# Row maxima of causal attention: the diagonal 128x128 blocks gathered into tiles of their own, copied by ScalarE, masked by GpSimd and reduced by VectorE from SBUF

**Trace summary.** The page is one execution under the profiler, slowest core; times in us unless marked ns, Lnnn a source line. Parts: engine busy times, 40 slices in busy tenths (PEclk is TensorE's granted clock), DMA queues, the critical chain, the costliest instruction groups (busy, mean ns, idle before and its releaser), DMA issues.

```text
span 2027.5 us, 47741 instructions
## 1 busy us (share of the span) xinstructions
PE 1857.9 (92%) x17942; PEld 1062.8 (52%) x17942; DVE 1633.4 (81%) x4447; ACT 1080.6 (53%) x1417; POOL 820.2 (40%) x825
## 2 busy tenths in 40 slices
PE   5687889999999999999999999999989999999996
PEld 2233434455445454545454445444535888887773
DVE  7898899988988988898889888988886476654566
ACT  1466665655656566556556655655546554444431
POOL 1012134424323433343334344323244288776653
PEclk7689999999999999999999999999989999999998
DMA  4335601202021202121112111112112566885797
GB/s 135 105 112 170 226 5 56 70 17 81 17 54 46 78 23 65 33 70 38 49 36 62 38 49 49 48 38 65 46 46 81 145 104 132 173 148 97 182 250 225
DMA packets 109664, 175.67 MB, mean 87 GB/s; under 512 B 14577, under 2 KB 80377, under 8 KB 108289
## 3 DMA queue, kind: packets, MB, share of 16 engines
q1 hardware_dynamic: 82656, 136.37, 22.6%
q0 software_dynamic: 26592, 36.00, 9.8%
q10 hardware_dynamic: 192, 0.26, 0.1%
HBM read 76.43 MB, written 70.44 MB: 72 GB/s over the span
## 4 chain that ended last, share of the span: by engine, by line
PE 48%; DVE 32%; issue 5%; ACT 4%; DMA 4%; SPq 3%; POOL 3%; POOLq 0%; ACTq 0%; DVEq 0%
PE bank L1802 10%; DVE bank L1241 8%; PE bank L1834 6%; DVE max_part L1235 6%; PE misc L1788 5%; PE bank L1765 5%; PE bank L1741 4%; PE bank L1854 4%; PE bank L1845 3%; ACT arena L1038 3%; PE pv L1788 3%; PE bank L1715 2%; PE bank L1881 2%; SPq L633 2%; DVE silu_h L1282 2%
## 5 line engine op out<-in xcount | busy, mean ns | idle before, releaser
L1038 ACT ACTIVATE arena<-bank 128x1024 f32<-128x1024 f32 (+1 forms) x640 | 580.2, 939 | 306.3 <-PE bank L1765 302.8
L1241 DVE CUSTOM_DVE_ANT_0 bank<-bank,mask 128x512 f32<-128x512 f32 (+3 forms) x1024 | 472.6, 520 | 33.0 <-PE bank L1741 32.0
L852 POOL TENSOR_SCALAR_AFFINE_SELECT arena<-arena 128x512 f32<-128x512 f32 x256 | 161.2, 640 | 559.5 <-ACT arena L1038 558.8
L1802 PE MATMUL bank<-feat_parts,ffn_sb 128*128 128x512 f16 x1536 | 381.2, 383 | 1.2 <-ACT arena L1038 0.2
L1235 DVE TENSOR_REDUCE max_part<-bank 128x2 f32<-128x1024 f32 x256 | 312.8, 1222 | 12.6 <-PE bank L1741 11.2
L1765 PE MATMUL bank<-arena 50*128 50x256 f16 (+1 forms) x2560 | 222.8, 267 | 58.4 <-DVE max_part L1235 21.4
L915 POOL DMA_INDIRECT sum<-arena,feat x142 | 228.9, 1612 | 105.6 <-DVE arena L1467 55.2
L1741 PE MATMUL bank<-arena 48*128 48x512 f16 (+3 forms) x1536 | 221.3, 345 | 41.0 <-ACT arena L1038 11.5
L921 POOL TENSOR_TENSOR hidden<-silu_h,hidden 128x512 f16<-128x512 f32 x128 | 152.5, 1214 | 175.1 <-ACT hidden L1071 174.8
L1802 PEld LDWEIGHTS bank<-feat_parts,ffn_sb 128*128 128x128 f16 x1536 | 133.2, 98 | 167.3 <-issue 29.5
L1834 PE MATMUL bank<-parts,arena 128*128 128x256 f16 x1704 | 201.9, 276 | 5.3 <-DVE arena L1467 3.8
(11 more groups left out here) (218 smaller groups left out, 2485.8 us busy)
## 6 DMA issues: line engine op xcount, KB each, us to landing
arena<-parts SPq DMA_DIRECT2D x380, 64.0 KB, 2.2
feat<-lists SPq DMA_DIRECT2D x71, 265.0 KB
sum<-feat_parts SPq DMA_DIRECT2D x9, 1024.0 KB, 7.4
rows<-x SPq DMA_DIRECT2D x8, 1024.0 KB, 5.5
x_sb<-x SPq DMA_DIRECT2D x16, 512.0 KB, 5.1
sum<-norm SPq DMA_DIRECT2D x14, 512.0 KB, 3.4
ffn_parts<-hidden SPq DMA_DIRECT2D x8, 768.0 KB, 4.2
arena<-ffn_parts SPq DMA_DIRECT2D x8, 768.0 KB, 5.5
```

What stands on the lines that cost most here:

```text
L852: gp.affine_select(p, p, [[0, GH], [1, P]], ALU.is_ge, 0.0, 0, -1).then_inc(masked, 1)
L1038: sc.activation(to[:, :, lo:QC], of[:, :, lo:QC], ACT.Exp, scale=SCALE / QK_SCALE ** 2).then_inc(exp_done, 1)
L1241: last = vec.tensor_tensor_reduce(scored, scored, mask[:, 512 - nk:], scale=1.0, scalar=NEG, op0=ALU.add, op1=ALU.max, accum_out=max_part[ ...
L1802: last = mm(to[:, 512 * m:512 * m + 512], w_up[s][W_PART[i]][:, f, m * RH + h * P:m * RH + (h + 1) * P], feat_parts[:, A_PART[i], f, c * 5 ...
```

**Old kernel.**

| what | value |
|---|---|
| profiled execution, its span | 2029.24 us, 2027.5 us |
| TensorE matmul busy | 1857.9 us (92%) |
| VectorE busy | 1633.4 us (81%) |
| ScalarE busy | 1080.6 us (53%) |
| GpSimd busy | 820.2 us (40%) |
| chain that ended last, by engine | PE 48%, DVE 32%, issue 5%, ACT 4%, DMA 4% |
| GpSimd masking one 128x512 probability tile | 640 ns, 256 times |

**Reference program.**

```python
scores = jnp.einsum('...hqd,...hkd->...hqk', q, k) / np.sqrt(d_model)
scores = jnp.where(jnp.tri(seq_len, dtype=bool), scores, -1e30)
attn = softmax(scores)            # needs max over the allowed keys of each query
out = jnp.einsum('...hqk,...hkd->...qhd', attn, v)
```

**Modification.** The pieces of the maxima are cut anew. Of 9 chunks per pair of heads, two (numbers 1 and 5) now hold nothing but the eight diagonal 128x128 blocks; the other seven hold only unmasked keys and go through one plain reduction each, several outputs at once where a chunk has several pieces. A diagonal chunk is copied by ScalarE from PSUM to one of three SBUF buffers (`copy_max`, which also frees the PSUM buffer), masked there by GpSimd (`select_max`) and reduced from SBUF by VectorE (`diag_max`). Those three buffers take the room of three of the eight probability buffers. All the order lists and buffer lists are written anew.

```diff
-RING = 8
+RING = 5
+ARENA = 8
 MAX_CHUNKS = (
-    (((3, 0, 512, 0),), 24),
-    (((7, 0, 512, 0),), 28),
-    (((7, 512, 512, 0),), 29),
-    (((5, 0, 512, 0),), 14),
-    (((0, 0, 128, 0), (2, 0, 384, 128)), 3),
-    (((6, 0, 512, 0),), 16),
-    (((1, 0, 256, 0), (5, 512, 256, 256)), 10),
-    (((4, 0, 512, 0),), 21),
-    (((6, 512, 384, 0), (4, 512, 128, 384)), 17),
+    (((7, 0, 512, 0),), 0, 1, 512),
+    (((7, 896, 128, 0), (5, 640, 128, 128), (6, 768, 128, 256), (4, 512, 128, 384)), 1, 10, 128),
+    (((6, 0, 512, 0),), 20, 1, 512),
+    (((7, 512, 384, 0), (1, 0, 128, 384)), 2, 1, 128),
+    (((5, 0, 512, 0),), 10, 1, 512),
+    (((1, 128, 128, 0), (3, 384, 128, 128), (2, 256, 128, 256), (0, 0, 128, 384)), 9, 10, 128),
+    (((4, 0, 512, 0),), 30, 1, 512),
+    (((6, 512, 256, 0), (2, 0, 256, 256)), 22, 3, 256),
+    (((5, 512, 128, 0), (3, 0, 384, 128)), 14, 1, 128),
 )
+DIAG_AT = (1, 5)
+COPIES = 3
...
+            def select_max(b, g, p):                      # GpSimd
+                n = at_diag(b, g, p)
+                pool.wait_ge(diag_copied, n)
+                some = copy_of(n).rearrange("p (q n) -> p q n", n=P)
+                gp.affine_select(some, some, [[0, 2 * 4], [-1, P]], ALU.is_ge, NEG, 0, 1).then_inc(diag_masked, 1)
...
+            def copy_max(b, v, g, p):                     # ScalarE
+                n = at_diag(b, g, p)
+                if past(n - COPIES):
+                    act.wait_ge(diag_read, n - COPIES)
+                act.wait_ge(max_full, at_max(b, g, p))
+                sc.activation(copy_of(n), buffer_of(v, ("max", g, p))[:, :], ACT.Copy).then_inc(diag_copied, 1)
...
             def maxima(b, v, g, p):                       # VectorE
-                of = buffer_of(v, ("max", g, p))[:, :].rearrange("p (s n) -> p s n", s=2)
-                if p % NCH not in MASKED:
-                    vec.tensor_reduce(max_part[...], of, AX.X, ALU.max).then_inc(max_read, 1)
-                    return
-                for _, _, nk, at in pieces:
-                    for s in range(2):
-                        scored, to = of[:, s, at:at + nk], col + at // P
-                        last = vec.tensor_tensor_reduce(scored, scored, mask[:, 512 - nk:], scale=1.0, scalar=NEG, op0=ALU.add, op1=ALU.max,
-                                                        accum_out=max_part[:, s, i, to:to + 1])
-                last.then_inc(max_read, 1)
+                kept(g, p, buffer_of(v, ("max", g, p))[:, :].rearrange("p (s q n) -> p s q n", s=2, n=nk)).then_inc(max_read, 1)
+            def diag_max(b, g, p):
+                n = at_diag(b, g, p)
+                dve.wait_ge(diag_masked, n)
+                kept(g, p, copy_of(n).rearrange("p (s q n) -> p s q n", s=2, n=P)[:, :, :, 0:P]).then_inc(diag_read, 1)
...
+            def kept(g, p, of):
+                pieces, col, step, nk = MAX_CHUNKS[p % NCH]
+                many = sum(x[2] for x in pieces) // nk
+                to = max_part[:, :, p // NCH, col:col + (many - 1) * step + 1:step]
+                return vec.tensor_reduce(to, of, AX.X, ALU.max)
```

More of the change, by code:

```diff
@@ L46 @@
 DIAGS = 2 * STEPS
-RING = 8
+RING = 5
+ARENA = 8
 LAG = 4
-SEG = {0: 0, 2: 1, 1: 2, 5: 3, 6: 4, 4: 5, 3: 6, 7: 7}
+KEPT = 5
+SEG = {7: 0, 1: 1, 5: 2, 3: 3, 6: 4, 2: 5, 4: 6, 0: 7}
 MAX_CHUNKS = (
-    (((3, 0, 512, 0),), 24),
-    (((7, 0, 512, 0),), 28),
-    (((7, 512, 512, 0),), 29),
-    (((5, 0, 512, 0),), 14),
-    (((0, 0, 128, 0), (2, 0, 384, 128)), 3),
-    (((6, 0, 512, 0),), 16),
-    (((1, 0, 256, 0), (5, 512, 256, 256)), 10),
-    (((4, 0, 512, 0),), 21),
-    (((6, 512, 384, 0), (4, 512, 128, 384)), 17),
+    (((7, 0, 512, 0),), 0, 1, 512),
[7 more added lines that the diff above has]
+    (((5, 512, 128, 0), (3, 0, 384, 128)), 14, 1, 128),
 )
+DIAG_AT = (1, 5)
 NCH = len(MAX_CHUNKS)
-MASKED = [i for i, (pieces, _) in enumerate(MAX_CHUNKS) if any(k0 + nk == (qt + 1) * P for qt, k0, nk, _ in pieces)]
 MAXES = PAIRS * NCH
+OF_DIAG = [p % NCH in DIAG_AT for p in range(MAXES)]
+BLOCKS = sum(OF_DIAG)
+COPIES = 3
 TOPK = 2
@@ L121 @@
     "first": """
[L122 to L142, removed]
@@ L143 @@
-        scores:70 raw:13 values:67 scores:71 zero:3 scores:72 turn_out:13 normalise:13 max:0:14 max:0:15 values:68 share:11
-        scores:73 values:69 values:70 values:71 scores:74 scores:75 raw:14 max:0:16 values:72 scores:76 max:0:17 shifts:0 turn_out:14 normalise:14
-        scores:77 scores:78 load_x:0 values:73 values:74 values:75 scores:79 max_turn:0
+        max:1:0 max:1:1 max:1:2 select_max:1:1 max:1:3 share:0 scores:0 scores:1 max:1:4 max:1:5 scores:2
+        scores:3 values:0 values:1 diag_max:1:1 scores:4 select_max:1:5 max:1:6 raw:0 values:2 max:1:7 values:3
@@ new lines @@
+        scores:5 turn_out:0 normalise:0 scores:6 max:1:8 scores:7 values:4 values:5 raw:1 scores:8
+        scores:9 diag_max:1:5 max:1:9 values:6 values:7 max:1:10 max:1:11 values:8 max:1:12 select_max:1:10
+        scores:10 max:1:13 diag_max:1:10 values:9 max:1:14 scores:11 scores:12 load_x1 max:1:15 max:1:16 select_max:1:14 max:1:17 diag_max:1:14 shifts:1 qk:2
+        values:10 turn_out:1 normalise:1 share:1 share:2 max_turn:1 zero:0 zero:1 mods guards values:11 raw:2
+        scores:13 scores:14 scores:15 scores:16 values:12 scores:17 values:13 scores:18 values:14 turn_out:2 max:2:0 max:2:1 max:2:2 spread1:0 gates_out
@@ new lines @@
+        values:15 scores:19 scores:20 values:16 values:17 share:3 scores:21 max:2:3 max:2:4 normalise:2 values:18 values:19 raw:3 share:4 qk:3
+        scores:22 scores:23 turn_out:3 normalise:3 max:2:5 select_max:2:1 diag_max:2:1 values:20 values:21 raw:4
+        scores:24 scores:25 max:2:6 values:22 scores:26 max:2:7 turn_out:4 normalise:4 scores:27 max:2:8 values:23 select_max:2:5 diag_max:2:5
+        scores:28 values:24 values:25 max:2:9 max:2:10 max:2:11 raw:5 select_max:2:10 values:26 values:27 max:2:12 max:2:13 diag_max:2:10 share:5 turn_out:5
@@ new lines @@
+        normalise:5 scores:29 values:28 scores:30 scores:31 max:2:14 select_max:2:14 scores:32 values:29 max:2:15
+        scores:33 values:30 scores:34 max:2:16 values:31 scores:35 max:2:17 scores:36 diag_max:2:14 shifts:2 raw:6 values:32
+        scores:37 values:33 scores:38 max_turn:2 spread1:1 max:3:0 norm1 values:34 scores:39 values:35 max:3:1 max:3:2 select_max:3:1 values:36 turn_out:6
+        values:37 share:6 normalise:6 scores:40 scores:41 values:38 values:39 raw:7 scores:42 scores:43 turn:0 max:3:3 max:3:4 turn_out:7 normalise:7
@@ new lines @@
+        values:40 diag_max:3:1 scores:44 scores:45 values:41 raw:8 max:3:5 select_max:3:5 max:3:6 values:42
+        scores:46 max:3:7 max:3:8 turn_out:8 normalise:8 share:7 turn:1 scores:47 values:43 values:44 values:45 values:46
+        scores:48 zero:7 diag_max:3:5 max:3:9 scores:49 values:47 max:3:10 max:3:11 values:48 max:3:12 max:3:13 share:8 raw:9 select_max:3:10 qk:0
+        scores:50 zero:2 zero:5 zero:4 max:3:14 values:49 diag_max:3:10 scores:51 scores:52 turn_out:9 normalise:9 select_max:3:14 max:3:15
@@ new lines @@
+        scores:53 values:50 scores:54 max:3:16 max:3:17 values:51 values:52 raw:10 scores:55 scores:56 values:53
+        scores:57 scores:58 diag_max:3:14 values:54 values:55 shifts:3 max_turn:3 turn_out:10 scores:59 values:56 normalise:10 max:0:0 max:0:1 select_max:0:1
+        max:0:2 values:57 values:58 values:59 max:0:3 max:0:4 diag_max:0:1 zero:8 raw:11 scores:60 turn_out:11
+        scores:61 scores:62 normalise:11 scores:63 values:60 values:61 max:0:5 max:0:6 scores:64 values:62 max:0:7
@@ new lines @@
+        scores:65 raw:12 values:63 select_max:0:5 max:0:8 diag_max:0:5 max:0:9 share:9 share:10 qk:1 v:0 v:1
+        scores:66 scores:67 load_gates values:64 turn_out:12 normalise:12 max:0:10 select_max:0:10 max:0:11 values:65 max:0:12 max:0:13 share:11
+        scores:68 values:66 diag_max:0:10 scores:69 scores:70 scores:71 values:67 load_x:0 values:68 raw:13 max:0:14 max:0:15
+        scores:72 zero:6 zero:3 values:69 turn_out:13 normalise:13 scores:73 max:0:16 max:0:17 values:70 values:71 raw:14
@@ new lines @@
+        scores:4 values:2 values:3 raw:0 select_max:1:5 max:1:7 max:1:8 diag_max:1:5 op:0 rest:0 scores:5
+        scores:6 turn_out:0 normalise:0 var:0 max:1:9 max:1:10 qk:2 scores:7 norm2:0:0 values:4 select_max:1:10
+        scores:8 scores:9 norm2:0:1 values:5 values:6 scores:10 values:7 max:1:11 raw:1 scores:11 scores:12 turn_out:1 normalise:1 values:8 max:1:12 max:1:13
+        diag_max:1:10 halves:0 values:9 max:1:14 values:10 values:11 max:1:15 scores:13 ln:0 low:0 select_max:1:14
+        scores:14 max:1:16 values:12 max:1:17 raw:2 diag_max:1:14 shifts:1 scores:15 scores:16 values:13 values:14
@@ new lines @@
+        scores:17 max:2:0 router:0 route:0 max:2:1 max_turn:1 up:0:0 up:0:1 up:0:2 scores:18 max:2:2 up:0:3 up:0:4 up:0:5 turn_out:2 max:2:3 normalise:2
+        scores:19 values:15 scores:20 rank:0 place:0 values:16 scores:21 values:17 values:18 values:19 raw:3
```

(110 more changed lines are left out.)

231 lines of the change are left out of this document (82 added, 149 removed).

**Forecast.** It took TensorE and VectorE, tied by three PSUM buffers, as bounding together, with TensorE's busy time a floor near 192 us a batch. Sum: 2032 - 14 - 13 - 7 = 1998 us, range 1955 to 2045 us.

**Outcome.** The kernel now needs 0.7% more time.

The changed kernel takes 2048.26 us (median of 10 runs, 2043.08 to 2054.06) against 2032.96 us of the kernel before (10 runs, 2029.48 to 2041.82): a ratio of 1.007, 95% interval 1.0053 to 1.0087. It is slower, by 0.7%. The profiled execution took 2054.77 us, a little over the ten timed ones, so that the two traces lie 25.5 us apart where the medians lie 15.3 us apart.

The account below looks back on a forecast made before the run.

Parts of the forecast that it names:

- the sum itself: Whole kernel: 2032 us less 14 in the middle, 13 in the first batch and 7 at the start gives 1998 us.
- its term for the middle batches: Seven middle batches: a net gain of 2 us a batch, 14 us in all, from slowdown hidden in TensorE's busy time.
- The prediction's slower case: Seven middle batches: TensorE's 8 us paid in full, against 20 us won early; about 2068 us; slower by over 0.5%: 0.23.
- the 192 us that the prediction took for a batch: Middle batch of about 200 us: TensorE's busy time, taken as a floor near 192 us a batch.
- The price of a small matmul: Diagonal maxima on TensorE: 128 more matmuls of 128 columns a batch at 0.113 us busy each, 14.4 us.
- VectorE's saving: Maxima reductions on VectorE: 931 us replaced by 547 and about 156, a loss of about 228 us, some 28 a batch.
- VectorE's time does lie on the path: Middle batches: VectorE holds 32% of the chain that ended last, a share that can shrink; neither engine alone is the bound.
- the start: Start of the kernel, where the first group's maxima stand alone: a gain of about 7 us.
- batch 0: First batch, TensorE busy 154 of 200 us against VectorE's 172: a gain of 13 of VectorE's 28 us.
- batches 1 to 7: The seven middle batches: a gain of 14 us in all, 2 us a batch net.
- the experts and the output, which the prediction left alone: The last 400 us, mostly experts: no change was put in the forecast.

**Why the prediction was wrong.**

The prediction was 1998 us, faster; the kernel took 2048 us, slower.

- **The main cause: a wait that the new order lists make.** In batches 1 to 6 the rewritten lists bring VectorE to the statistics of the next batch's rows too early. The load of those rows cannot start before the last of GpSimd's scatters, indirect writes out of the same buffer, is done, and the rows landed 8.0 to 9.0 us after GpSimd had issued that scatter. VectorE came to the statistics 1.3 to 4.7 us ahead of the scatter and stood still 9.4 to 12.7 us in each of six batches, 61.3 us in all. TensorE, which needed a PSUM buffer or another product that VectorE had yet to deliver, stood still behind it for 51.7 us (43.8 + 7.9). With the statistics moved 25 to 37 steps later and nothing else changed the kernel took 1991.5 us, 57 us less. With the same wait made in five batches of the kernel before, that kernel went from 2034.4 to 2091.2 us.
- **The step that failed** is the sum itself, its term for the middle batches above all ("I take 2 us a batch net"). It added what each engine gains and pays, batch by batch, and put the rewritten order at nothing, without a reason. The order was as much a part of the change as the diagonal: with its wait the five batches 2 to 6 took 4.5 us more each (193.2 to 197.7), not 2 us less. What foretells the wait was at hand. In the kernel before the rows land 8.0 to 8.8 us after the last scatter is issued; the old loop has the statistics (`spread1:0`) 54 steps behind that scatter, where VectorE comes to them 17.8 us later, and the new loop has them 18 steps behind it, in proportion some 6 us (an estimate), which is less than 8. That the new loop has the statistics right behind the load (`load_x1 spread1:0`) is the weaker sign: the old list of batch 1 has the same, 26 steps behind the scatter, and cost 2.0 us. The Trainium skill, "DMA: Bandwidth & Descriptors", section "Rules for kernel authors", gives the rule, to issue a transfer early and wait on its semaphore late. The trace agrees: VectorE waited 8.2 us and more where it came to the rows before their load was issued, and not at all where 15 us lay between issue and use.
- **The other side was foreseen for the wrong reason.** The prediction's slower case was TensorE paying 8 us a batch for 96 more, smaller matmuls, with five probability buffers tightening its waits for ScalarE. Neither came. In batches 2 to 6 TensorE was busy 185.9 us a batch before and 183.3 us in the kernel with the statistics moved; the 192 us that the prediction took for a batch belong to a stretch of 200 us, longer than a batch of 193.2. The price of a small matmul was the busy time of its group, 3.6 us for 32, or 0.113 us each. But there the matmuls came two by two, and a pair's time counts up to the modelled end of a matmul of 0.22 us, while the next matmul starts earlier: from the start of a pair to the next start passed 0.067 us (median of 16 pairs) before and 0.056 us (median of 81) in the kernel with the statistics moved, where most come eight in a row. At 0.056 us the 64 pairs more are 3.6 us, an estimate, where 14.4 were put. The waits of the maxima's and the scores' matmuls for ScalarE's exponentials fell from 25 us (13.9 + 11.5) to 8 (4.9 + 3.2) over the span, and the waits for the new copies add 3.0.
- **VectorE's saving was sized at 228 us and was 100** (1633.4 to 1533.4 us busy). The sum added the 145.7 us of accumulator reads to the masked reductions, but those reads lie under the next instruction, and consecutive instructions overlap by about 0.1 us at their ends. In the kernel before:

```profile
683.97 0.14 DVE L1241 DVE_READ_ACCUMULATOR2_ANT max_part<- 128x1 f32 x1
683.97 0.33 DVE L1241 CUSTOM_DVE_ANT_0 bank<-bank,mask 128x128 f32<-128x128 f32 x1
684.22 0.14 DVE L1241 DVE_READ_ACCUMULATOR2_ANT max_part<- 128x1 f32 x1
684.22 0.33 DVE L1241 CUSTOM_DVE_ANT_0 bank<-bank,mask 128x128 f32<-128x128 f32 x1
```

  A masked piece of 128 columns costs 0.25 us from start to start (683.97 to 684.22), not 0.33 + 0.14.
- **What was right.** VectorE's time does lie on the path although TensorE shows 92% busy: with every diagonal reduction done twice VectorE was busy 145 us longer and the kernel took 108 us more, 0.74 us for each. The Trainium skill, "Perfetto Trace Analysis", says at its head that matmul busy time is a bad metric of how near a kernel is to its roof, because matmuls are pipelined. The case gives this much: with 96 matmuls more a batch, TensorE's busy time of a batch fell by 2.6 us (185.9 to 183.3), so it is not set by the work alone. No run shows batches 2 to 6 below that busy time, though (188.2 us a batch is the least). Nor does a run tell how much of the 2.1% by which the kernel without the wait beats the one before comes from the diagonal blocks, and how much from the new lists.
- **Where the sum was lucky.** Without the wait the start lost 5.0 us (72.4 to 67.4), where 7 were forecast; batch 0 lost 6.6 us, where 13 were forecast (and 0.7 us in the trace of the changed kernel, whose order is the same there, with a granted clock of 0.84 instead of 0.90 from 100 to 235 us); batches 1 to 7 lost 35.3 us, where 14 were forecast, 25.2 of them in batches 2 to 6 (5.0 each) and 12.0 from batch 7 to the experts, while batch 1 took 1.9 us more; and the experts and the output, which the prediction left alone, took 9.2 us more. That the sum, 1998, lies near the 1991 us of that kernel is luck: terms that were wrong both ways offset each other.
- **Left alone, and not neutral:** the experts and the output. With the old last list put back they take 431.4 us in the trace, as before the change, instead of 440.5; the whole took 1985.3 instead of 1991.5 us, but on another chip, on which the kernel before was faster too (2029.6 against 2034.4 us), so that what the list costs the whole is not settled.

**What to carry to other kernels.**

When a change comes with a new static order, the order is a change of its own: go through each engine's list for a consumer of loaded data, follow it back to whatever frees the buffer for that load (here the scatters, not the load itself), and compare the time between the two, in the new order, with the time that the trace shows from the one to the landing (here 8 to 9 us). Where two engines are tied by a few buffers, a wait of one becomes for the most part a wait of the other (here 51.7 of 61.3 us), however good the averages look. And take an engine's saving from start-to-start times or from its total busy time, not from a sum of groups whose instructions overlap.

**What the runs showed of the hardware.**

The granted clock of TensorE fell during the long wait. In the changed kernel VectorE's wait in batch 3 kept TensorE idle from 695.6 to 705.0 us; by stretches around it (busy us of PE, PEld, DVE, ACT, POOL; granted clock; DMA):

```profile
690.00:695.00 5.00, 5.00 (x55) 2.43 (x52) 1.33 (x2) 4.09 (x7) 4.07 (x6) 1.00 0.33 109
695.00:705.00 10.00, 0.58 (x5) 0.09 (x3) 3.04 (x11) 0.00 (x0) 2.23 (x3) 0.67 0.31 106
705.00:707.00 2.00, 2.00 (x5) 0.72 (x6) 1.97 (x3) 0.00 (x0) 0.00 (x0) 0.50 0.00 0
...
709.00:712.00 3.00, 3.00 (x36) 1.34 (x34) 2.93 (x6) 2.39 (x5) 2.01 (x2) 1.00 0.00 0
```

Behind this idle stretch of 9.4 us TensorE ran at 0.50 of full speed, the lower of its two levels (1.2 instead of 2.4 GHz), from 705 to 707 us, and was back at 1.00 from 709 us. Six matmuls of 512 columns took 2.74 us there, where the trace elsewhere has six in 1.47 us, so that about 1.3 us come on top of the wait. Over batches 2 to 6 TensorE was busy 185.5 us a batch with the wait and 183.3 without it.

The length that the trace shows for a small matmul is not its price. A matmul of 128 columns of the maxima shows about 0.22 us, but from the start of a pair of them to the next matmul passed 0.056 us (median of 81 pairs, from 650 to 843 us, in the kernel with the statistics moved).
